# Three layer norms in two halves of four tiles, and a second attention that turns its tokens through four PSUM banks

## The chip, the cores and the metric

The kernel runs on one core of one Trainium2 chip. Its time is the device time of one launch in microseconds (us), and of several runs the median is taken. The engines are TensorE (PE; PEld is its weight load), VectorE (DVE), ScalarE (ACT), GpSimd (POOL) and SyncE, whose queue (SP) issues the DMAs. Each engine works through its own list in order; semaphores join the lists.

## The reference

Four layers in a row on x of 4 x 256 tokens and 256 channels, each a sublayer behind a layer norm with its result added to x:

```python
x = x + _L0_xattn_ref(_layernorm(x, axis=-1), ctx_2048, mask_BxSxS2_ff0, ...)
x = x + _L0_ffn_ref(_layernorm(x, axis=-1), ...)
x = x + _L1_xattn_ref(_layernorm(x, axis=-1), ctx_2048, itok_BxS_0_1023, ...)
x = x + _L1_ffn_ref(_layernorm(x, axis=-1), ...)

def _layernorm(x, axis=-1, eps=1e-05):
    m = jnp.mean(x, axis=axis, keepdims=True)
    v = jnp.var(x, axis=axis, keepdims=True)
    return (x - m) / jnp.sqrt(v + eps)
```

The first sublayer is a cross attention with quantised linear layers (16 heads of 16), the second a mixture of 8 experts, the third a cross attention over compressed queries and keys with a window of segments, and the fourth a causal grouped attention followed by 32 experts and a shared one. The change lies in the norms of the first three.

## The kernel before

x stays in SBUF as eight tiles of 128 tokens, token in the partition, 256 channels along it (`x[:, t, :]`). The program is a row of stages, each a block whose engines start together and end together at a barrier: the first attention (tiles named qa_), the first experts (f_), the second attention (la_), into whose group loop the preparation of the grouped attention (ga_) is laid, and the last experts (f_ again). Within a stage the order of each engine's work is the order in which its function is written; nothing reorders it.

The eight PSUM accumulators are `bank[0]` to `bank[7]`, 2 KB a partition each. Products in full precision are made of three matmuls on a high and a low part of each operand (`split3`, lines 84 to 86): ACT writes the rounded high part, DVE or POOL the rest.

`Norm` (line 114) is shared by the three stages. `vector_normalise` on DVE makes, for eight tiles, the statistics (L143), their aggregation (L146), one addition of epsilon over eight columns (L148), waits for the reciprocal root, and normalises the eight tiles into `xn` (L158), tile by tile with a semaphore increment each. `gpsimd_rstd` on POOL makes the root, one power of -0.5 over the eight columns (L166).

What follows the norm differs:

- First attention. DVE goes on with splits of the key and value weights (L376) and the context (L380), on which PE's first products wait, then quantises `xn`. ACT has rounded the weights (L351) and the context (L354) meanwhile.
- First experts. PE turns the tokens in four batches of two tiles each (`tensor_transpose`, L176, four transposes a batch) into two accumulators in turn; ACT copies each turned batch rounded to `h_hi` (`scalar_hi`, L182), DVE writes the rest to `h_lo` (`vector_lo`, L189), and this `h_lo` frees the accumulator for the batch after the next. Ahead of `h_hi`, ACT's list has the router weights (L1077), the work for the second attention's weights (L830, L832, L836) and the first two experts' weights (L1084). POOL waits for all eight tiles of `xn` before it splits the router weights (L1052).
- Second attention. PE first turns the keys into banks 4 and 5 (L2151), then the tokens as in the first experts, into banks 0 and 1 in turn, then computes the compressed queries: twelve matmuls of 512 columns with W_dq, two groups of six, into banks 2 and 3. ACT rounds each group (L2128), DVE writes its rest (L2142), and the stage's group loop begins behind a barrier. Banks 6 and 7 are not used before that loop. On POOL the split of W_dq (L2116) stands ahead of the power.

The last two norms (grouped attention and last experts) have code of their own and are not touched.

Of the kernel before, what the change touches and what calls it, by code (L numbers as in the profile page):

```python
# [11 lines left out]
ALU = mybir.AluOpType  # L12
# [100 lines left out]
class Norm:  # L113
# [3 lines left out]
    def __init__(self, env, tag, mem, rms_weight=None, dst=None):  # L117
        self.e, self.tag, self.rms = env, tag, rms_weight
# [3 lines left out]
        self.square = sb("square", [P, D]) if rms_weight is not None else None  # L122
        self.var_eps = sb("var_eps", [P, NT])
        self.rstd = sb("rstd", [P, NT])
        self.xn = sb("xn", [P, NT, D]) if dst is None else dst
# [5 lines left out]
    def scalar_stats(self, act):  # L131

        for t in range(NT):
            if t:
                act.wait_ge(self.s_stats, t)
            act.activation(self.square[:], self.e.x[:, t, :], ACT.Square,
                           accum_out=self.moments[:, t, 0:1]).then_inc(self.s_stats, 1)

    def vector_normalise(self, dve, kept=None):
        x = self.e.x  # L140
        if self.rms is None:
            for t in range(NT):
                dve.bn_stats(self.stats[:, t, :], x[:, t, :]).then_inc(self.s_stats, 1)  # L143
            for t in range(NT):
                dve.wait_ge(self.s_stats, t + 1)
                dve.bn_aggr(self.moments[:, t, :], self.stats[:, t, :]).then_inc(self.s_moments, 1)  # L146
            dve.wait_ge(self.s_moments, NT)
            dve.tensor_scalar(self.var_eps[:], self.moments[:, :, 1], 1e-5, None, ALU.add).then_inc(self.s_var, 1)  # L148
        else:
            dve.wait_ge(self.s_stats, NT)  # L150
            dve.tensor_scalar(self.var_eps[:], self.moments[:, :, 0], 1.0 / D, 1e-5,
                              ALU.mult, ALU.add).then_inc(self.s_var, 1)
        dve.wait_ge(self.s_rstd, 1)
        if kept is not None:
            dve.wait_ge(kept, 1)
        for t in range(NT):
            if self.rms is None:
                dve.tensor_scalar(self.xn[:, t, :], x[:, t, :], self.moments[:, t, 0:1], self.rstd[:, t:t + 1],  # L158
                                  ALU.subtract, ALU.mult).then_inc(self.s_xn, 1)
            else:  # L160
                dve.scalar_tensor_tensor(self.xn[:, t, :], x[:, t, :], self.rstd[:, t:t + 1], self.rms[:],
                                         ALU.mult, ALU.mult).then_inc(self.s_xn, 1)
# [2449 lines left out]
```

## Time and profile before

| what | us |
| --- | --- |
| median of 3 runs (1286.52 to 1289.13) | 1288.65 |
| the profiled execution, its own time | 1289.74 |
| its span in the trace | 1287.9 |
| PE busy in the span | 1169.9 |
| DVE busy in the span | 918.8 |
| ACT busy in the span | 737.8 |
| POOL busy in the span | 532.4 |

The span runs from the first to the last instruction of the profiled execution; the rest of its time lies around it. All places in the text are in us from the span's start. Sums of durations are made against this one execution and then set beside the median. A timeline row gives the start, the busy time of the merged instructions, the engine, the line and the operation with its tiles, and in brackets how long the engine had stood before and what released it; no bracket means that it had not stood.

### The profile page before, as it was taken

What the parts mean: (1) busy time and instruction counts of PE and PEld (TensorE: products, weight loads), DVE (VectorE), ACT (ScalarE), POOL (GpSimd) and SP (SyncE); (2) the same over time, 40 slices, a digit from 0 to 9 for tenths busy, and PEclk for the clock granted to TensorE, in tenths of its full rate; (3) what the DMA queues carried; (4) which work ended last, traced back from release to release, by engine and by line L of the source; (5) the groups of instructions that cost most, each with busy time, mean ns of one, the idle gap of its engine ahead of it and who ended that gap; (6) DMA issues with size and microseconds to landing.
All of it is one profiled execution on the core that took longest, in us unless ns stands there. A gap on an engine that the chain in (4) does not pass through costs nothing. (4 is left out here: it accounts for less than half of the span.)

```text
span 1287.9 us, 22855 instructions
## 1 busy us (share of the span) xinstructions
PE 1169.9 (91%) x8092; PEld 1030.4 (80%) x8094; DVE 918.8 (71%) x2553; ACT 737.8 (57%) x1825; POOL 532.4 (41%) x725
## 2 busy tenths in 40 slices
PE   4798578999699999969999999999898999999998
PEld 2666357888578878869999999999897788888887
DVE  7798755845567877678888888888896545444544
ACT  2488353333288878666777777777575333333332
POOL 0565241222056455464567565566443221222221
PEclk9899789999789999979999999999898999999999
DMA  7000011221010000113114213123220333333231
GB/s 301 2 1 2 28 48 55 82 79 45 17 72 1 2 1 2 34 36 112 38 38 131 60 38 107 38 50 66 47 59 1 107 115 115 115 115 109 97 111 62
DMA packets 32064, 81.69 MB, mean 63 GB/s; under 512 B 5448, under 2 KB 9160, under 8 KB 30672
## 3 DMA queue, kind: packets, MB, share of 16 engines
q1 hardware_dynamic: 31952, 80.24, 20.1%
q8 instruction: 65, 1.06, 0.3%
q14 instruction: 47, 0.39, 0.1%
HBM read 60.13 MB, written 1.21 MB: 48 GB/s over the span
## 5 line engine op out<-in xcount | busy, mean ns | idle before, releaser
L1058 POOL TENSOR_TENSOR f_w_lo<-f_stage,f_w_hi 128x768 fp32r<-128x768 f32 x49 | 93.4, 1906 | 322.0 <-ACT f_w_hi L1084 322.0
L1714 POOL TENSOR_TENSOR ga_prob<-ga_prob,ga_rinv 128x128 f32<-128x128 f32 (+1 forms) x256 | 121.3, 511 | 111.4 <-DVE ga_rinv L1869 111.4
L1128 ACT ACTIVATE f_act_hi<-bank 128x512 fp32r<-128x512 f32 x98 | 58.7, 599 | 174.4 <-DVE bank L1233 174.4
L84 PE MATMUL bank<-f_h_hi,f_w_hi 128*128 128x512 f32 x392 | 155.0, 395 | 0.0
L85 PE MATMUL bank<-f_h_lo,f_w_hi 128*128 128x512 f32 x392 | 154.5, 394 | 0.0
L86 PE MATMUL bank<-f_h_hi,f_w_lo 128*128 128x512 f32 x392 | 153.8, 392 | 0.0
L1229 DVE TENSOR_TENSOR f_silu_weighted<-bank,f_wb 128x512 f32<-128x512 f32 x96 | 66.3, 691 | 114.7 <-ACT bank L1120 112.6
L1782 ACT ACTIVATE ga_prob<-ga_prob,ga_nmax 128x128 f32<-128x128 f32 (+1 forms) x256 | 113.4, 444 | 20.7 <-DVE ga_nmax L91 20.7
L1721 POOL TENSOR_TENSOR ga_swap<-ga_swap,ga_sin 128x512 f32<-128x512 f32 (+1 forms) x80 | 97.4, 1229 | 47.6 <-DMA ga_swap<-ga_raw 47.0
L84 PE MATMUL bank<-f_w_hi,f_act_hi 128*128 128x256 f32 x392 | 111.0, 283 | 4.8 <-DVE f_act_lo L1235 4.8
L1235 DVE TENSOR_TENSOR f_act_lo<-bank,f_act_hi 128x512 fp32r<-128x512 f32 x98 | 67.8, 692 | 65.2 <-ACT f_act_hi L1128 65.2
L86 PE MATMUL bank<-f_w_hi,f_act_lo 128*128 128x256 f32 x392 | 110.9, 283 | 0.0
L85 PE MATMUL bank<-f_w_lo,f_act_hi 128*128 128x256 f32 x392 | 110.9, 283 | 0.0
L1120 ACT ACTIVATE bank<-bank 128x512 f32<-128x512 f32 x96 | 55.9, 582 | 82.7 <-PE bank L86 82.7
L2204 POOL TENSOR_TENSOR la_prob<-la_prob,la_rinv 128x512 f32<-128x512 f32 x64 | 66.2, 1044 | 61.9 <-DVE la_rinv L2317 61.9
L84 PE MATMUL bank<-ga_h_hi,ga_w_hi 128*128 128x256 f32 x288 | 85.8, 298 | 5.5 <-DVE ga_h_lo L1504 5.5
L84 PE MATMUL bank<-ga_T_hi 128*128 128x256 f32 x256 | 76.5, 299 | 13.4 <-DVE ga_T_lo L1864 10.0
L86 PEld LDWEIGHTS bank<-f_h_hi,f_w_lo 128*128 128x128 f32 x392 | 74.1, 189 | 16.6
L91 DVE CUSTOM_DVE_ANT_0 ga_prob<-bank,ga_causal 128x128 f32<-128x128 f32 (+1 forms) x256 | 80.6, 351 | 7.2 <-PE bank L86 6.9
L84 PEld LDWEIGHTS bank<-f_h_hi,f_w_hi 128*128 128x128 f32 x392 | 74.4, 190 | 13.1
L85 PEld LDWEIGHTS bank<-f_h_lo,f_w_hi 128*128 128x128 f32 x392 | 74.5, 190 | 12.3
L1776 ACT ACTIVATE ga_T_hi<-ga_roped 128x512 fp32r<-128x512 f32 (+1 forms) x80 | 47.1, 589 | 62.8 <-DVE ga_roped L1860 62.5
(342 smaller groups left out, 3876.0 us busy)
## 6 DMA issues: line engine op xcount, KB each, us to landing
f_wb<-f_w_rows SPq DMA_DIRECT2D x40, 512.0 KB, 4.0
f_stage<-in_f_weights SPq DMA_DIRECT2D x49, 384.0 KB, 3.0
ga_swap<-ga_raw SPq DMA_DIRECT2D x128, 128.0 KB, 2.3
ga_stage_wo<-in_ga_wo SPq DMA_DIRECT2D x4, 1024.0 KB, 7.6
ga_stage_w<-in_ga_w SPq DMA_DIRECT2D x2, 1408.0 KB, 6.1
ga_stage_w<-in_ga_w SPq DMA_DIRECT2D x2, 1152.0 KB, 5.9
la_wo<-in_la_wo SPq DMA_DIRECT2D x1, 2048.0 KB, 14.8
ga_swap<-ga_raw SPq DMA_DIRECT2D x32, 64.0 KB, 2.0
```

What stands on the lines that cost most here:

```text
L84: pe.matmul(out, ah, bh, start=start, stop=False, skip_group_check=True)
L85: pe.matmul(out, ah, bl, start=False, stop=False, skip_group_check=True)
L86: return pe.matmul(out, al, bh, start=False, stop=stop, skip_group_check=True)
L91: return dve.tensor_tensor_reduce(out, scores, mask, -1.0, LARGE, ALU.add, ALU.min, nmax)
L1058: pool.tensor_tensor(w_lo[j][:], stage[j][:], w_hi[j][:].bitcast(F32), ALU.subtract).then_inc(s_lo, 1)
L1128: act.activation(act_hi[c][:], UP[c][:], ACT.Copy).then_inc(s_ahi, 1)
L1229: dve.tensor_tensor(sgw[:], GATE[c][:], wb[r % NWB][:, c * CH:(c + 1) * CH], ALU.mult).then_inc(s_sgw, 1)
L1235: dve.tensor_tensor(act_lo[c][:], UP[c][:], act_hi[c][:].bitcast(F32), ALU.subtract).then_inc(s_alo, 1)
L1714: pool.tensor_tensor(prob[:, h, cols], prob[:, h, cols], rinv[:, h, t:t + 1].broadcast_to([P, cols.stop - cols.start]), ALU.mult).then_inc ...
L1721: pool.tensor_tensor(piece(swap, m), piece(swap, m), table(sin, m), ALU.mult).then_inc(s_sin, 1)
L1782: act.activation(prob[:, h, cols], prob[:, h, cols], ACT.Exp, scale=-1.0, bias=nmax[:, h, t:t + 1], accum_out=rsum[:, h, t:t + 1]).then_in ...
L2204: pool.tensor_tensor(prob[:, u], prob[:, u], rinv[:, u, :].unsqueeze(2).broadcast_to([P, 2, S]), ALU.mult).then_inc(s_prob, 1)
```

## The change

The statistics, aggregations and epsilon are written for tiles 0 to 3 and then for tiles 4 to 7; the power is taken over four columns, twice, and the normalising of each four tiles waits for its own power. This holds for the three users of `Norm`: first attention, first experts, second attention. In the second attention the four batches of turned tokens go to `bank[0]`, `bank[1]`, `bank[6]` and `bank[7]`, one each, so the wait for `h_lo` ahead of the third and fourth batch has no instance any more; the first experts keep two accumulators and that wait. The parameters `rms_weight`, `dst` and `kept`, which no caller used, are gone with their code; no instruction came from them.

```diff
-    def vector_normalise(self, dve, kept=None):
+    def vector_normalise(self, dve):
         x = self.e.x
-        if self.rms is None:
-            for t in range(NT):
+        for half in range(2):
+            tiles = range(4 * half, 4 * half + 4)
+            for t in tiles:
                 dve.bn_stats(self.stats[:, t, :], x[:, t, :]).then_inc(self.s_stats, 1)
-            for t in range(NT):
+            for t in tiles:
                 dve.wait_ge(self.s_stats, t + 1)
                 dve.bn_aggr(self.moments[:, t, :], self.stats[:, t, :]).then_inc(self.s_moments, 1)
-            dve.wait_ge(self.s_moments, NT)
-            dve.tensor_scalar(self.var_eps[:], self.moments[:, :, 1], 1e-5, None, ALU.add).then_inc(self.s_var, 1)
...
-        dve.wait_ge(self.s_rstd, 1)
...
+            dve.wait_ge(self.s_moments, 4 * half + 4)
+            dve.tensor_scalar(self.var_eps[:, 4 * half:4 * half + 4], self.moments[:, 4 * half:4 * half + 4, 1], 1e-5, None,
+                              ALU.add).then_inc(self.s_var, 1)
+        for half in range(2):
+            dve.wait_ge(self.s_rstd, half + 1)
+            for t in range(4 * half, 4 * half + 4):
                 dve.tensor_scalar(self.xn[:, t, :], x[:, t, :], self.moments[:, t, 0:1], self.rstd[:, t:t + 1],
                                   ALU.subtract, ALU.mult).then_inc(self.s_xn, 1)
...
     def gpsimd_rstd(self, pool):
-        pool.wait_ge(self.s_var, 1)
-        pool.tensor_tensor(self.rstd[:], self.var_eps[:], self.e.minus_half[:], ALU.pow).then_inc(self.s_rstd, 1)
+        for half in range(2):
+            tiles = slice(4 * half, 4 * half + 4)
+            pool.wait_ge(self.s_var, half + 1)
+            pool.tensor_tensor(self.rstd[:, tiles], self.var_eps[:, tiles], self.e.minus_half[:, tiles],
+                               ALU.pow).then_inc(self.s_rstd, 1)
 
     def tensor_transpose(self, pe, banks):
         for b in range(B):
             pe.wait_ge(self.s_xn, 2 * b + 2)
-            if b >= 2:
-                pe.wait_ge(self.s_lo, b - 1)
-            bank = banks[b % 2][:].rearrange("p (k t q) -> p k t q", k=KD, t=2)
+            if b >= len(banks):
+                pe.wait_ge(self.s_lo, b - len(banks) + 1)
+            bank = banks[b % len(banks)][:].rearrange("p (k t q) -> p k t q", k=KD, t=2)
...
+            turn_banks = bank[0:2] + bank[6:8]
...
-                norm.scalar_hi(act, bank[0:2], h_hi)
+                norm.scalar_hi(act, turn_banks, h_hi)
...
-                norm.vector_lo(dve, bank[0:2], h_hi, h_lo)
+                norm.vector_lo(dve, turn_banks, h_hi, h_lo)
...
-                norm.tensor_transpose(pe, bank[0:2])
+                norm.tensor_transpose(pe, turn_banks)
```

DVE's list at the start of the first attention, with its waits, before:

```order
L143 BN_STATS qa_bn_stats<-x 128x6 [waits x_loaded]
L143 BN_STATS qa_bn_stats<-x 128x6 x7
L146 BN_AGGR qa_moments<-qa_bn_stats 128x2 [waits qa_stats_done] x8
L148 TENSOR_SCALAR qa_var_eps<-qa_moments 128x8 [waits qa_moments_done]
L158 TENSOR_SCALAR qa_xn<-x,qa_moments,qa_rstd 128x256 [waits qa_rstd_done]
L158 TENSOR_SCALAR qa_xn<-x,qa_moments,qa_rstd 128x256 x7
L376 TENSOR_TENSOR qa_wkv_lo<-qa_wkvT,qa_wkv_hi 128x1024 [waits qa_hi_ready,qa_xn_ready]
```

and after the change (its lines are 7 to 12 lower):

```order
L136 BN_STATS qa_bn_stats<-x 128x6 [waits x_loaded]
L136 BN_STATS qa_bn_stats<-x 128x6 x3
L139 BN_AGGR qa_moments<-qa_bn_stats 128x2 [waits qa_stats_done] x4
L141 TENSOR_SCALAR qa_var_eps<-qa_moments 128x4 [waits qa_moments_done]
L136 BN_STATS qa_bn_stats<-x 128x6 x4
L139 BN_AGGR qa_moments<-qa_bn_stats 128x2 [waits qa_stats_done] x4
L141 TENSOR_SCALAR qa_var_eps<-qa_moments 128x4 [waits qa_moments_done]
L146 TENSOR_SCALAR qa_xn<-x,qa_moments,qa_rstd 128x256 [waits qa_rstd_done]
L146 TENSOR_SCALAR qa_xn<-x,qa_moments,qa_rstd 128x256 x3
L146 TENSOR_SCALAR qa_xn<-x,qa_moments,qa_rstd 128x256 [waits qa_rstd_done]
L146 TENSOR_SCALAR qa_xn<-x,qa_moments,qa_rstd 128x256 x3
L364 TENSOR_TENSOR qa_wkv_lo<-qa_wkvT,qa_wkv_hi 128x1024 [waits qa_hi_ready,qa_xn_ready]
```

The first wait for the root now stands behind the second half's statistics, and a second wait stands in the middle of the normalising. The first experts and the second attention have the same rows under their own names.

PE's list in the second attention from the turned keys to the first product, with its waits, before. A semaphore is printed by the first name that its number had: `qa_residual_step` is here the one that counts `h_lo`.

```order
L2151 MATMUL bank5<-ident,la_keys 128x128 x4
L176 MATMUL bank0<-ident,la_xn 128x128 [waits la_xn_ready]
L176 MATMUL bank0<-ident,la_xn 128x128 x3
L176 MATMUL bank1<-ident,la_xn 128x128 [waits la_xn_ready]
L176 MATMUL bank0<-ident,la_xn 128x128 [waits qa_residual_step,la_xn_ready]
L176 MATMUL bank1<-ident,la_xn 128x128 [waits qa_residual_step,la_xn_ready]
L84 MATMUL bank2<-la_h_hi,la_w_dq_hi 128x512 [waits qa_residual_step,la_w_dq_split]
```

and after:

```order
L2140 MATMUL bank5<-ident,la_keys 128x128 x4
L164 MATMUL bank0<-ident,la_xn 128x128 [waits la_xn_ready]
L164 MATMUL bank0<-ident,la_xn 128x128 x3
L164 MATMUL bank1<-ident,la_xn 128x128 [waits la_xn_ready]
L164 MATMUL bank6<-ident,la_xn 128x128 [waits la_xn_ready]
L164 MATMUL bank7<-ident,la_xn 128x128 [waits la_xn_ready]
L84 MATMUL bank2<-la_h_hi,la_w_dq_hi 128x512 [waits qa_residual_step,la_w_dq_split]
```

The order is the same; the third and fourth batch have other banks and one wait less, and the first product keeps its wait for the second `h_lo`.

## Rows read from the trace of the kernel before

**Rows 1.** The page, busy time of each engine and its share of the span.

```profile
PE 1169.9 (91%) x8092; PEld 1030.4 (80%) x8094; DVE 918.8 (71%) x2553; ACT 737.8 (57%) x1825; POOL 532.4 (41%) x725
```

**Rows 2.** Timeline of the first attention's start: start, busy, engine, line, operation, idle before.

```profile
5.62 2.71 DVE L143 BATCH_NORM_STATS2 qa_bn_stats<-x 128x6 f32<-128x256 f32 x8 [5.62 <-DMA x<-in_x]
...
8.24 0.63 DVE L146 BATCH_NORM_AGGREGATE qa_moments<-qa_bn_stats 128x2 f32<-128x6 f32 x8
8.90 0.17 DVE L148 TENSOR_SCALAR qa_var_eps<-qa_moments 128x8 f32<-128x8 f32 x1
9.16 1.65 POOL L166 TENSOR_TENSOR qa_rstd<-qa_var_eps,minus_half 128x8 f32<-128x8 f32 x1 [5.66 <-DVE qa_var_eps L148]
...
9.77 1.06 ACT L351 ACTIVATE qa_wkv_hi<-qa_wkvT 128x1024 fp32r<-128x1024 f32 x1 [6.00 <-DMA la_ctxT<-in_ctxT]
...
10.84 2.67 DVE L158 TENSOR_SCALAR qa_xn<-x,qa_moments,qa_rstd 128x256 f32<-128x256 f32 x8 [1.76 <-POOL qa_rstd L166]
...
13.55 1.23 DVE L376 TENSOR_TENSOR qa_wkv_lo<-qa_wkvT,qa_wkv_hi 128x1024 fp32r<-128x1024 f32 x1
...
15.96 0.79 PE L84 MATMUL bank<-qa_wkv_hi,qa_c_hi 128*128 128x512 f32 x1 [15.96 <-DVE qa_c_lo L380]
```

**Rows 3.** Timeline of the first experts' start, ACT's list up to the first h_hi.

```profile
160.36 0.42 ACT L1077 ACTIVATE f_wr_hi<-f_wr 128x256 fp32r<-128x256 f32 x1 [9.35 <-DMA f_before<-in_before]
...
163.20 1.56 ACT L1084 ACTIVATE f_w_hi<-f_stage 128x768 fp32r<-128x768 f32 x2
164.47 0.73 POOL L1052 TENSOR_TENSOR f_wr_lo<-f_wr,f_wr_hi 128x256 fp32r<-128x256 f32 x1 [2.80 <-DVE f_xn L158]
164.66 1.06 ACT L182 ACTIVATE f_h_hi<-bank 128x512 fp32r<-128x512 f32 x2
```

**Rows 4.** Timeline of the second attention up to its last split.

```profile
334.63 2.71 DVE L143 BATCH_NORM_STATS2 la_bn_stats<-x 128x6 f32<-128x256 f32 x8 [0.96 <-PEq L62]
...
335.10 0.73 POOL L2116 TENSOR_TENSOR la_w_dq_lo<-la_w_dq,la_w_dq_hi 128x256 fp32r<-128x256 f32 x1 [15.05 <-ACT la_w_dq_hi L2121]
...
338.17 1.65 POOL L166 TENSOR_TENSOR la_rstd<-la_var_eps,minus_half 128x8 f32<-128x8 f32 x1 [2.33 <-DVE la_var_eps L148]
339.85 2.68 DVE L158 TENSOR_SCALAR la_xn<-x,la_moments,la_rstd 128x256 f32<-128x256 f32 x8 [1.76 <-POOL la_rstd L166]
340.64 1.57 PEld L176 LDWEIGHTS bank<-ident,la_xn 128*128 128x128 f32 x8 [4.47 <-DVE la_xn L158]
...
342.44 0.69 DVE L189 TENSOR_TENSOR la_h_lo<-bank,la_h_hi 128x512 fp32r<-128x512 f32 x1
...
343.24 1.57 PEld L176 LDWEIGHTS bank<-ident,la_xn 128*128 128x128 f32 x8 [1.03 <-DVE la_xn L158]
...
344.87 0.78 PE L84 MATMUL bank<-la_h_hi,la_w_dq_hi 128*128 128x512 f32 x1
...
347.57 0.63 PE L84 MATMUL bank<-la_h_hi,la_w_dq_hi 128*128 128x512 f32 x1
...
348.53 0.39 PE L84 MATMUL bank<-la_h_hi,la_w_dq_hi 128*128 128x512 f32 x1
...
348.99 0.39 PE L86 MATMUL bank<-la_h_hi,la_w_dq_lo 128*128 128x512 f32 x1
...
350.04 0.69 DVE L2142 TENSOR_TENSOR la_qcT_lo<-bank,la_qcT_hi 96x512 fp32r<-96x512 f32 x1 [0.91 <-ACT la_qcT_hi L2128]
```

**Rows 5.** Single lines: the power over two and over eight columns, minimum/median/maximum in ns.

```profile
L1552 POOL TENSOR_TENSOR f_rstd<-f_var_eps,minus_half x4: 690/694/703, 925.4 to 993.7; 128x2 f32<-128x2 f32 x4
L166 POOL TENSOR_TENSOR qa_rstd<-qa_var_eps,minus_half x1: 1647/1647/1647, 9.2 to 9.2; 128x8 f32<-128x8 f32 x1
```

**Rows 6.** Timeline of the first experts' routing, where DVE and POOL work beside each other.

```profile
183.61 1.40 POOL L911 TENSOR_TENSOR la_wa_lo<-la_exact,la_wa_hi 96x256 fp32r<-96x256 f32 x2 [0.21 <-ACT la_wa_hi L852]
183.72 0.64 DVE L1193 TENSOR_SCALAR f_no_expert<-f_no_expert 128x8 f32<-128x8 f32 x1
```

**Rows 7.** Busy times by stretch: PE, PEld, DVE, ACT, POOL, granted clock, DMA share, GB/s.

```profile
358.00:362.00 4.00, 4.00 (x20) 4.00 (x21) 2.25 (x10) 3.44 (x9) 0.00 (x0) 0.53 0.53 217
```

More of the change, by code:

```diff
@@ L113, with __init__ @@
 class Norm:
-    def __init__(self, env, tag, mem, rms_weight=None, dst=None):
-        self.e, self.tag, self.rms = env, tag, rms_weight
+    def __init__(self, env, tag, mem):
+        self.e, self.tag = env, tag
         sb = lambda n, s, d=F32: env.sb(f"{tag}_{n}", s, d, mem)
@@ L121, in __init__ @@
         self.moments = sb("moments", [P, NT, 2])
-        self.square = sb("square", [P, D]) if rms_weight is not None else None
         self.var_eps = sb("var_eps", [P, NT])
         self.rstd = sb("rstd", [P, NT])
-        self.xn = sb("xn", [P, NT, D]) if dst is None else dst
+        self.xn = sb("xn", [P, NT, D])
         s = lambda n: env.sem(f"{tag}_{n}")
@@ L129, in __init__ @@
         self.s_tr, self.s_hi, self.s_lo = s("xT_in_psum"), s("xT_hi_ready"), s("xT_lo_ready")
-    def scalar_stats(self, act):
-        for t in range(NT):
[L134 to L137, printed above, removed]
-    def vector_normalise(self, dve, kept=None):
+    def vector_normalise(self, dve):
         x = self.e.x
-        if self.rms is None:
-            for t in range(NT):
+        for half in range(2):
+            tiles = range(4 * half, 4 * half + 4)
+            for t in tiles:
@@ L143, in vector_normalise @@
                 dve.bn_stats(self.stats[:, t, :], x[:, t, :]).then_inc(self.s_stats, 1)
-            for t in range(NT):
+            for t in tiles:
                 dve.wait_ge(self.s_stats, t + 1)
                 dve.bn_aggr(self.moments[:, t, :], self.stats[:, t, :]).then_inc(self.s_moments, 1)
-            dve.wait_ge(self.s_moments, NT)
-            dve.tensor_scalar(self.var_eps[:], self.moments[:, :, 1], 1e-5, None, ALU.add).then_inc(self.s_var, 1)
[L149 to L152, printed above, removed]
@@ L153, in vector_normalise @@
-        dve.wait_ge(self.s_rstd, 1)
[L154 to L157, printed above, removed]
+            dve.wait_ge(self.s_moments, 4 * half + 4)
[4 more added lines that the diff above has]
+            for t in range(4 * half, 4 * half + 4):
@@ L181, in scalar_hi @@
             act.wait_ge(self.s_tr, b + 1)
-            act.activation(hi[:, :, b * S:(b + 1) * S], banks[b % 2][:].rearrange("p (k q) -> p k q", k=KD),
+            act.activation(hi[:, :, b * S:(b + 1) * S], banks[b % len(banks)][:].rearrange("p (k q) -> p k q", k=KD),
                            ACT.Copy).then_inc(self.s_hi, 1)
@@ L188, in vector_lo @@
             cols = slice(b * S, (b + 1) * S)
-            dve.tensor_tensor(lo[:, :, cols], banks[b % 2][:].rearrange("p (k q) -> p k q", k=KD),
+            dve.tensor_tensor(lo[:, :, cols], banks[b % len(banks)][:].rearrange("p (k q) -> p k q", k=KD),
                               hi[:, :, cols].bitcast(F32), ALU.subtract).then_inc(self.s_lo, 1)
```

3 lines of the change are left out of this document (removed).

## The prediction

> **What bounds the kernel now.** I read the page first: over the whole span TensorE (PE) is busy 91% and VectorE (DVE) 71% [rows 1]. That average says nothing about the three places that the change touches, because there PE mostly stands. So I went to the timeline of each of them, in order of time, and then to the single lines whose price I needed.
>
> *First attention* [rows 2]. The reader is to see one chain on one engine after another. x lands at 5.62 us and DVE begins: eight statistics, eight aggregations, one addition of epsilon that ends at 8.90 + 0.17 = 9.07. GpSimd (POOL) starts the power -0.5 at 9.16 and takes 1.65. DVE stands for 1.76 meanwhile, then normalises eight tiles from 10.84 to 10.84 + 2.67 = 13.51. Its next work, the split of the key and value weights, follows at 13.55 without an idle bracket, so the normalising held it and not its input, which ScalarE (ACT) had ready at 9.77 + 1.06 = 10.83. PE's first product waits for DVE too, at 15.96. What ends the norm earlier starts everything behind it earlier.
>
> *First experts* [rows 3]. Here ACT sets the pace. It starts its list at 160.36 when a load lands, works through it, has the first expert's weights in hand from 163.20 to 164.76, and turns to the first h_hi (L182) at 164.66 with no idle bracket: it waited for nothing. POOL's f_wr_lo did wait 2.80 for the last normalised tile.
>
> *Second attention* [rows 4]. The same chain of DVE, POOL, DVE (334.63 to 339.85 + 2.68 = 342.53), then PE turns the first two batches (340.64), stands 1.03 until the first h_lo (342.44) frees an accumulator, turns the other two from 343.24 and starts the twelve products with W_dq at 344.87. The stage's last split, at 350.04, follows the last product at once.
>
> **The change part by part.** *Three more DVE additions and three more POOL powers.* A power over eight columns costs 1.65, over two 0.69 [rows 5]; a straight line between gives 1.01 for four, and the two rows are its bounds. A DVE addition over eight columns costs 0.17 [rows 2]; over four I take the same.
>
> *First attention.* Eight statistics take 8.24 - 5.62 = 2.62, eight aggregations 8.90 - 8.24 = 0.66 [rows 2]; half of each, and 0.17, put the first addition's end at 5.62 + 1.31 + 0.33 + 0.17 = 7.43. POOL starts 0.09 later and has the first half's factors at 8.53. DVE needs another 1.81 for the second half's, until 9.24, so the first wait is gone whole: normalising can start near 9.27. The first power lies beside statistics, which should not matter: POOL's w_dq_lo lay beside them in the second attention and cost its 0.73 [rows 4].
>
> The second power starts at 9.35, beside the normalising. Two outcomes. If both run at their price, factors come at 10.36, the first four tiles end issue at 9.27 + 1.33 = 10.60, nothing waits, and the norm ends at 9.27 + 2.67 = 11.94: 1.57 saved. If the two engines exclude each other, the sum of both is paid, 9.27 + 2.67 + 1.01 = 12.95 and some hundredths for handing over, 13.0: 0.5 saved. The rows point at exclusion: DVE's tensor_scalar on a tile in SBUF took 0.64 when it started 0.11 after a POOL subtraction [rows 6], and 0.17 for the same eight columns with POOL idle [rows 2]; it ended at 183.72 + 0.64 = 184.36, about where the first of the two subtractions, 0.70 each, ended. Normalising is the same kind of instruction. No row shows one beside a power, though. I take 0.5.
>
> The Trainium skill's page "SBUF — State Buffer", section "Who interferes with whom", speaks against this half of the change: a tensor_scalar that uses both of DVE's ports and a GpSimd instruction lock each other out, and "the other fully blocks" for the whole instruction. By that rule 0.5 is right; without it, 1.57. The trace agrees for a subtraction, with the 0.64 above; for a power no run here shows it yet.
>
> The saved time passes on: DVE works without an idle bracket past 13.55 [rows 2], and the weights for what follows are there. POOL has nothing behind the powers until the queries are scaled. No DMA is moved.
>
> *First experts.* I cost it at nothing: the same 0.5 on the norm's end (or 1.57) is covered by ACT's list, which lets h_hi begin at 164.66 whatever the norm does [rows 3]. Were that cover gone, 0.5 to 1.57 more would be saved. f_wr_lo starts earlier on POOL; nothing before 164.66 waits for it.
>
> *Second attention, the norm.* By the same sum it ends 0.5 earlier, at 342.0 instead of 342.53.
>
> *Second attention, four accumulators.* The waits for h_lo ahead of the third and fourth batch go, with their 1.03. Sixteen weight loads take 2 x 1.57 = 3.14 [rows 4]; begun between 339.1 and 340.1 (the first two tiles are normalised before or after the second power) they end by 343.2. What is late next is h_lo itself: DVE can begin it only behind its last normalising, 342.0, and two of them at 0.69 end near 343.4. There the products start, against 344.87: 1.45 saved, of which some 0.5 is the norm's and some 0.95 the banks'. The four-bank half has little on the path beyond that, because DVE, not the banks, then paces.
>
> *The clock of the products.* Before, PE ran them at 1.2 GHz until 348.0 and at 2.4 after it: a step is (347.57 - 344.87) / 6 = 0.45 at first and 0.23 at last [rows 4]. The twelve took 348.99 + 0.23 - 344.87 = 4.35. All at 1.2 GHz would be 5.4, all at 2.4 some 2.8. PE's turns and products now form one run of work instead of two with a gap of 1.03, and a longer one ahead of the products; I take 3.6, between the ends and nearer to the row as it was: 0.75 saved, with 1.05 lost and 1.55 saved as bounds. Behind the products stand a copy and a split, unchanged.
>
> *Sum.* 0.5 + 0 + 1.45 + 0.75 = 2.7. The profiled execution took 1289.74 (span 1287.9 and 1.8 around it), so 1287.0; it lay 1.09 above the median of the three runs, 1288.65, so against that median **1285.9**. A measurement of this kernel can tell about 0.2%, 2.6 us, from no change; the three runs alone spread over 2.6.
>
> **The rivals.**
> *A: no exclusion.* The power computes long on few numbers and may leave DVE's ports alone. For it: no row shows the pair; against it: rows 6. Both norms end 1.57 earlier. In the second attention the turns start at 339.1, the first two h_lo end near 342.5 and the products start there: 2.35 saved, and 0.7 for the clock. 1.57 + 2.35 + 0.7 = 4.6: **1284.0**.
> *B: slower, by the clock.* After the second attention's preparation PE enters its main loop at 1.2 GHz; the granted clock is still 0.53 from 358 to 362 [rows 7]. If the shorter preparation makes PE enter so that the rise comes later, each us of PE's work before it costs half a us. With the products at their lower bound, 0.5 + 1.45 - 1.05 = 0.9 is saved, so the loop must stay low for 2 us of work longer to lose it, 7 us longer to be seen; 10 us longer gives 1288.65 - 0.9 + 5 = **1292.8**. Against it: the loop's own work raised the clock before and is not changed.
> *C: the banks move the wait and the clock pays nothing.* PE starts earlier but the rise stays where it was in time, so the earlier steps are all of the dear kind. Then 0.5 + 1.45 less up to 1.05, about 1.4: **1287.2**, no change that can be told. For it: the step price halved at one moment, 348.0, in mid run. That the change does not do what it says is excluded: the order of instructions has the new rows.
>
> **How the numbers follow.** My forecast has 0.55, A 0.28, C 0.11, B 0.06. The forecast's own range, 1284.9 to 1287.0, comes from the clock's bounds halved and the spread of medians. The range over the cases reaches to A's time less 0.8 and to C's plus 0.5: 1283.2 to 1287.7. Faster by over 0.2% means below 1286.07: somewhat over half of the forecast (0.31) and nearly all of A (0.26) make 0.57; slower is B less its mild half and some noise, 0.05; the rest, 0.38, is within 0.2%.
>
> **What would show it.** Right: DVE has no 1.76 ahead of the normalising in any of the three norms; among the eight normalising steps of the first and second attention one takes about 1 us more than its 0.41, or the second power takes well over 1.0; PE has no 1.03 between the turns; the products start 1.2 to 1.7 earlier after the stage's start; the first experts' h_hi starts as long after its stage's start as before. Wrong: all eight steps at 0.41 and the second power near 1.0 (then A); a first experts stage shorter by 0.5 or more; twelve products that take 4.35 or longer (then C); a main loop that runs long at the low clock (then B); a power over four columns that costs 1.65.

## The result and the profile after

The changed kernel takes 1280.99 us in the median of 19 runs (1275.34 to 1288.6), the kernel before 1287.36 in 19 runs beside them (1283.09 to 1293.43): a ratio of 0.9945, 95% interval 0.993 to 0.996, that is 5 to 9 us faster. The ratio isn't the quotient of the medians, which lie 6.37 apart; the means, 1281.21 and 1288.22, lie 7.0 apart. Two later measurements gave 0.9957 (0.9938 to 0.9976) and 0.9962 (0.9943 to 0.9981). The forecast of 1285.9 was too small a gain: the time lies below its range, and below the 1283.2 that the range over the cases reaches. Of the 4.9 between forecast and time, 1.29 is the starting point, since the kernel before has 1287.36 in 19 runs and had 1288.65 in three; the rest is gain.

The profiled execution of the changed kernel took 1286.15 us, span 1284.4; only two of its 19 runs took longer, so its end says little and its stages much. The page, busy time of each engine, answers to [rows 1]:

```profile
PE 1166.2 (91%) x8094; PEld 1029.0 (80%) x8094; DVE 920.3 (72%) x2556; ACT 737.6 (57%) x1825; POOL 534.7 (42%) x728
```

No engine has less work. PE's busy time is 3.7 lower for the same matmuls, at a mean granted clock of 0.964 instead of 0.960 in the profiled execution; what else is gained lies in waits. *First attention*, timeline, answers to [rows 2]:

```profile
5.68 1.41 DVE L136 BATCH_NORM_STATS2 qa_bn_stats<-x 128x6 f32<-128x256 f32 x4 [5.68 <-DMA x<-in_x]
...
7.65 1.01 POOL L153 TENSOR_TENSOR qa_rstd<-qa_var_eps,minus_half 128x4 f32<-128x4 f32 x1 [4.15 <-DVE qa_var_eps L141]
...
9.27 2.83 DVE L146 TENSOR_SCALAR qa_xn<-x,qa_moments,qa_rstd 128x256 f32<-128x256 f32 x8
9.44 1.24 POOL L153 TENSOR_TENSOR qa_rstd<-qa_var_eps,minus_half 128x4 f32<-128x4 f32 x1 [0.78 <-DVE qa_var_eps L141]
12.14 1.23 DVE L364 TENSOR_TENSOR qa_wkv_lo<-qa_wkvT,qa_wkv_hi 128x1024 fp32r<-128x1024 f32 x1
...
14.55 0.79 PE L84 MATMUL bank<-qa_wkv_hi,qa_c_hi 128*128 128x512 f32 x1 [14.55 <-DVE qa_c_lo L368]
```

DVE's wait of 1.76 is gone: the normalising has no idle bracket. It starts at 9.27 with the second power beside it, and takes 2.83 where it took 2.67. The first key/value product comes 14.55 - 5.68 = 8.87 us after x lands; before it was 15.96 - 5.62 = 10.34. So 1.47 is saved here, not 0.5. The next line takes the eight steps singly (minimum, median and maximum in ns):

```profile
L146 DVE TENSOR_SCALAR qa_xn<-x,qa_moments,qa_rstd x8: 406/407/412, 9.3 to 11.7; 128x256 f32<-128x256 f32 x8
```

No step is lengthened. The 0.16 that the eight take longer fits a wait of the fifth for the second power: four steps are issued by 9.27 + 2.67 / 2 = 10.60, the power ends at 9.44 + 1.24 = 10.68, and handing over takes some hundredths.

*First experts*, timeline of ACT's list, answers to [rows 3]:

```profile
157.26 0.42 ACT L1065 ACTIVATE f_wr_hi<-f_wr 128x256 fp32r<-128x256 f32 x1 [8.51 <-DMA f_before<-in_before]
...
161.56 1.06 ACT L170 ACTIVATE f_h_hi<-bank 128x512 fp32r<-128x512 f32 x2
```

From the landing that starts the list to the first h_hi it is 161.56 - 157.26 = 4.30, as before (164.66 - 160.36), and h_hi has no idle bracket: in this execution the list still paces. The way from this stage's start to the second attention's is 176.61 and was 178.15, so one of the prediction's signs of being wrong came in this pair; e2, e8 and e11 take it up.

*Second attention*, timeline, answers to [rows 4]:

```profile
330.69 1.40 DVE L136 BATCH_NORM_STATS2 la_bn_stats<-x 128x6 f32<-128x256 f32 x4 [0.96 <-PEq L62]
...
334.28 2.84 DVE L146 TENSOR_SCALAR la_xn<-x,la_moments,la_rstd 128x256 f32<-128x256 f32 x8
334.45 1.25 POOL L153 TENSOR_TENSOR la_rstd<-la_var_eps,minus_half 128x4 f32<-128x4 f32 x1 [0.77 <-DVE la_var_eps L141]
335.07 3.68 PE L164 MATMUL bank<-ident,la_xn 128*128 128x128 f32 x16 [2.43 <-DVE la_xn L146]
...
337.03 1.36 DVE L177 TENSOR_TENSOR la_h_lo<-bank,la_h_hi 128x512 fp32r<-128x512 f32 x2
...
338.54 0.76 PE L84 MATMUL bank<-la_h_hi,la_w_dq_hi 128*128 128x512 f32 x1
...
340.38 0.57 PE L85 MATMUL bank<-la_h_lo,la_w_dq_hi 128*128 128x512 f32 x1
340.78 0.40 PE L86 MATMUL bank<-la_h_hi,la_w_dq_lo 128*128 128x512 f32 x1
...
342.17 0.39 PE L86 MATMUL bank<-la_h_hi,la_w_dq_lo 128*128 128x512 f32 x1
...
344.59 0.47 PE L84 MATMUL bank<-la_wa_hi,la_qcT_hi 96*128 96x512 f32 x1 [2.03 <-PEq L2093]
```

All sixteen turns stand in one row without the 1.03 between them. The first W_dq product comes 338.54 - 330.69 = 7.85 after the stage's start instead of 344.87 - 334.63 = 10.24: 2.39 saved. The step still halves in mid run (0.43 to 0.23, about 340.7); the twelve take 342.17 + 0.23 - 338.54 = 3.86 instead of 4.35.

The marks of all profiles are in this table, since the time of the whole program hides them. The stretches are s1, from x landed to the first key/value product; s2, from there to the second attention's start; s3, from that start to the first W_dq product; s4, from the same start to ACT's first copy of the grouped attention's weights (ga_w_hi), inside the group loop; s5, from the first statistic of the grouped attention's norm to the end of the span. Between the points where s4 ends and s5 begins every profile has 141.3 to 141.4.

| kernel | ratio, 95% interval | s1 | s2 | s3 | s4 | s5 |
| --- | --- | --- | --- | --- | --- | --- |
| before | | 10.34 | 318.67 | 10.24 | 34.96 | 776.94 |
| before, again (e11) | | 10.35 | 316.43 | 10.24 | 33.61 | 776.59 |
| changed | 0.9945, 0.993 to 0.996 | 8.87 | 316.14 | 7.85 | 31.50 | 780.91 |
| changed, again (e8) | 0.9957, 0.9938 to 0.9976 | 8.87 | 317.77 | 7.85 | 31.56 | 776.96 |
| changed, third (e10) | 0.9962, 0.9943 to 0.9981 | 8.87 | 316.72 | 7.85 | 31.49 | 776.95 |
| e1, halves in first attention | 0.9986, 0.9967 to 1.0004 | 8.87 | 317.59 | 10.24 | 34.94 | 776.90 |
| e2, halves in first experts | 0.9989, 0.9973 to 1.0004 | 10.34 | 316.40 | 10.22 | 35.10 | 776.91 |
| e3, second attention's part | 0.9968, 0.9949 to 0.9986 | 10.35 | 318.21 | 7.84 | 31.40 | 776.90 |
| e4, all halves, two accumulators | 0.9959, 0.9944 to 0.9975 | 8.87 | 315.66 | 8.76 | 31.68 | 780.38 |
| e5, four accumulators alone | 0.9981, 0.9965 to 0.9998 | 10.34 | 316.73 | 9.48 | 33.00 | 778.15 |
| e6, W_dq subtraction late | one execution | 8.86 | 315.67 | 8.01 | 31.43 | 780.34 |
| e7, turns added in PE's pauses | 0.9947, 0.9928 to 0.9965 | 8.86 | 316.83 | 7.76 | 29.12 | 776.21 |
| e9, the same again | 0.995, 0.9933 to 0.9967 | 8.87 | 317.65 | 7.76 | 29.13 | 779.55 |

The stretches s1 and s3 repeat within some hundredths in every profile with the same code. s2 and s5 don't: s5 is 776.2 to 777 or 778 to 781, and s2 moves over 3 us, and in both the profiles with whole and with halved norms overlap. Four profiles have the second attention's code of before (before, e11, e1, e2): their s4 is 34.96, 33.61, 34.94 and 35.10.

### The profile page after: what moved, and what is told of

The parts are those of the page before. It is cut to its first block and busy times, and to the rows that moved or that the text cites. A ratio compares the mean times of both kernels' runs of the same rounds, so it can differ in the third digit from the quotient of the medians.

```text
span 1284.4 us, 22861 instructions
## 1 busy us (share of the span) xinstructions
PE 1166.2 (91%) x8094; PEld 1029.0 (80%) x8094; DVE 920.3 (72%) x2556; ACT 737.6 (57%) x1825; POOL 534.7 (42%) x728
```

## The experiments

The diffs are against the changed kernel. In e1 to e5 `Norm` takes a number of parts, 1 (the norm whole, as before) or 2, and `turn_banks` is `bank[0:2]` where two accumulators are meant.

**e1, halves in the first attention alone.**

```diff
-            norm = Norm(env, "qa", prep)
+            norm = Norm(env, "qa", prep, 2)
...
-        norm = early or Norm(env, tag, mem)
+        norm = early or Norm(env, tag, mem, 1)
...
-            norm = Norm(env, "la", prep)
+            norm = Norm(env, "la", prep, 1)
...
-            turn_banks = bank[0:2] + bank[6:8]
+            turn_banks = bank[0:2]
```

> Halves in the first attention's norm alone; the other two norms whole, two accumulators in the second attention. Theory T (the two engines overlap in the norm, and the shorter stand of PE keeps its clock up besides): from x landing to PE's first product 8.9 us as after the change (10.3 before), and from x landing to the group loop's first turn 34.8 (37.7 before), because the second group of key and value products no longer falls into a low stretch; against the kernel before 1.5 to 3 us faster. Rival L (the clock's place in the one execution was chance): 8.9 for the first, but 36.2 or more for the second, and 1.5 faster. Rival E (the engines exclude each other, as I predicted): 9.9 and 0.5 faster.

Measured: 1287.0 against 1288.2, ratio 0.9986 (0.9967 to 1.0004). s1 is 8.87, so the exclusion of power and normalising falls here a second time: 1.47 of the norm's time goes and stays gone. The time alone could not have told that; its interval holds 1.5 us and none. From x landing to the group loop's first turn it is 35.70, between T's 34.8 and L's 36.2. T's second half is not borne out: the granted clock is 0.50 from 24.8 to 31.6, and the second group of key and value products starts inside, at 28.7. The five profiles with this norm whole have 36.0 to 37.7 on that way, the eight with halves 34.75 to 35.8, so the 1.47 is not lost again before the loop.

**e2, halves in the first experts alone.**

```diff
-            norm = Norm(env, "qa", prep)
+            norm = Norm(env, "qa", prep, 1)
...
-        norm = early or Norm(env, tag, mem)
+        norm = early or Norm(env, tag, mem, 2)
...
-            norm = Norm(env, "la", prep)
+            norm = Norm(env, "la", prep, 1)
...
-            turn_banks = bank[0:2] + bank[6:8]
+            turn_banks = bank[0:2]
```

> Halves in the first experts' norm alone. Theory T: nothing on the path, since ACT's list lets the first h_hi begin; from the stage's first statistics to h_hi 7.5 to 8.2 us as before, by when the loads land, and the time within 1 us of the kernel before. Rival F (the first experts gave 1.5 of the gain, as the one pair of traces has it: 178.15 before, 176.61 after, from this stage's start to the next): 1.5 us faster and about 176.6 for that stretch.

Measured: 1288.44 against 1288.2, ratio 0.9989 (0.9973 to 1.0004). From ACT's f_wr_hi to its first h_hi it is 4.30, as before; from f_wr_hi to the second attention's start 174.75, before 174.27; from the stage's start to there 177.50, not F's 176.6. So no gain of F's size is seen. s2's 316.40 is lower than in the first profile of before, but the second profile of before has 316.43 with the norm whole.

ACT's cover is not whole, though. In e11, with the norm whole, the load landed 2.6 after the stage's start instead of 3.9, and ACT was ready before the tokens were turned:

```profile
158.18 0.42 ACT L1077 ACTIVATE f_wr_hi<-f_wr 128x256 fp32r<-128x256 f32 x1 [8.10 <-DMA f_before<-in_before]
...
161.01 1.57 ACT L1084 ACTIVATE f_w_hi<-f_stage 128x768 fp32r<-128x768 f32 x2
162.71 0.60 ACT L182 ACTIVATE f_h_hi<-bank 128x512 fp32r<-128x512 f32 x1
```

The first h_hi stands 0.13 (162.71 less 161.01 + 1.57) and comes 4.53 behind f_wr_hi, where all other profiles have 4.30 or 4.31. Where that load lands 2.6 to 2.75 after the stage's start, the fourth and last h_hi begins 10.62 or 10.63 after it with the norm whole (e1, e3, e11) and 10.38 to 10.48 with halves (e2, e4, e6, e7, e8). In such executions the halves win some 0.2 here, which is less than the scatter behind it.

**e3, the second attention's part alone** (halves and four accumulators).

```diff
-            norm = Norm(env, "qa", prep)
+            norm = Norm(env, "qa", prep, 1)
...
-        norm = early or Norm(env, tag, mem)
+        norm = early or Norm(env, tag, mem, 1)
```

> Halves and four accumulators in the second attention alone. Theory T: from the stage's start to the first product with W_dq 7.85 us (10.24 before), to the loop's first product 13.9 (16.8 before); 2.4 to 3.5 faster. Rival E (exclusion): first product at 8.8, 1.5 to 2.2 faster. Rival G (the gain of the whole change sits in this stage and in the loop behind it): 5 us or more faster by this part alone.

Measured: 1284.67, ratio 0.9968 (0.9949 to 0.9986), 4.1 us of 1288. s3 is 7.84 and s4 31.40, and the loop's first product comes 13.8 after the stage's start: T's marks hold, and E's 8.8 falls. The time can't tell T from G, since its interval, 1.8 to 6.6 us, holds both; the marks give 3.56 against the first profile of before and 2.21 against e11. Most of the change's gain is here, and it doesn't need the first attention's.

**e4, three norms in halves, two accumulators.**

```diff
-            turn_banks = bank[0:2] + bank[6:8]
+            turn_banks = bank[0:2]
```

> All three norms in halves, but two accumulators in the second attention. Theory T: the first product with W_dq starts some 8.7 us after the stage's start, between the 10.24 of before and the 7.85 of after, so the four accumulators are worth 0.8 there; against the kernel before some 5 us faster, against the changed kernel about 1 slower. Rival D (DVE paces, the banks give nothing beyond the norm): 7.9 to 8.1 and the time of the changed kernel. Rival W (the wait for h_lo grows by what the norm saves): 9.5 or more.

Measured: 1283.42, ratio 0.9959 (0.9944 to 0.9975). The timeline of PE and DVE in the second attention shows the accumulator's wait come back in a smaller size:

```profile
334.50 1.97 PE L165 MATMUL bank<-ident,la_xn 128*128 128x128 f32 x8 [2.43 <-DVE la_xn L146]
336.46 1.36 DVE L178 TENSOR_TENSOR la_h_lo<-bank,la_h_hi 128x512 fp32r<-128x512 f32 x2
...
337.30 1.94 PE L165 MATMUL bank<-ident,la_xn 128*128 128x128 f32 x8 [0.83 <-DVE la_h_lo L178]
...
338.89 0.78 PE L84 MATMUL bank<-la_h_hi,la_w_dq_hi 128*128 128x512 f32 x1
```

PE stands 0.83 for h_lo, and the first product comes 338.89 - 330.13 = 8.76 after the stage's start, 0.91 later than with four accumulators. That is T's 8.7; D's 8.1 and W's 9.5 fall. Yet s4 is 31.68 against 31.50: of the 0.91 only 0.18 is left at ga_w_hi. The products start later and so more of them run at 2.4 GHz; from the first product to the loop's first it is 5.58 against 6.05. So beside halved norms the accumulators gave back most of what they win in this one profile; e6, whose first product is 0.16 late, has an s4 of 31.43. That it is always so is not shown, since s4 has moved by over 1 us without any edit (before and e11).

**e5, four accumulators alone.**

```diff
-            norm = Norm(env, "qa", prep)
+            norm = Norm(env, "qa", prep, 1)
...
-        norm = early or Norm(env, tag, mem)
+        norm = early or Norm(env, tag, mem, 1)
...
-            norm = Norm(env, "la", prep)
+            norm = Norm(env, "la", prep, 1)
```

> The change's four accumulators alone: all three norms whole as before. Theory K (the second attention's 2.39 us of fixed gain is 1.48 from the halves and 0.91 from the accumulators, and the two need not each other): PE's second run of turnings follows the first at once, the first W_dq product comes 3.3 to 3.6 us after the turnings begin (before 4.23, after 3.47) and 9.3 to 9.6 us after the stage's start (before 10.24), so about 0.9 earlier; time 1286.5 to 1288 if before is at 1288. Rival P (VectorE's normalising and its h_lo set the start of the products, and the accumulators only move PE's wait): PE's 1.03 pause goes but the first product stays at 10.1 to 10.3 after the stage's start; time as before. On the clock: theory L2 (the length of the low stretches in this stage follows how early the normalised tiles come) expects them at 13.7 + 10.2 as in every whole-norm profile; rival: 10.2 + 6.8 as with the halves.

Measured: 1284.85 against 1288.13, ratio 0.9981 (0.9965 to 0.9998), a shorter time than the 1286.5 to 1288 that K gave; K's 0.9 lies in the interval. PE and DVE in the second attention:

```profile
338.65 3.46 PE L165 MATMUL bank<-ident,la_xn 128*128 128x128 f32 x16 [4.94 <-DVE la_xn L146]
340.45 1.53 DVE L178 TENSOR_TENSOR la_h_lo<-bank,la_h_hi 128x512 fp32r<-128x512 f32 x2
...
342.12 0.47 PE L84 MATMUL bank<-la_h_hi,la_w_dq_hi 128*128 128x512 f32 x1
```

K's marks hold: sixteen turns in one run, the first product 3.47 after the turns begin and 342.12 - 332.64 = 9.48 after the stage's start. P falls. L2 falls too: the norms are whole, and the low stretches are 6.8 and 10.2 long. The products ran at 2.4 GHz from the first on (0.47 for it, 0.23 a step behind it).

**e6, W_dq's subtraction behind both powers.**

```diff
             def _(pool):
+                norm.gpsimd_rstd(pool)
                 pool.wait_ge(s_wdq, 1)
                 pool.tensor_tensor(w_dq_lo[:], w_dq[:], w_dq_hi[:].bitcast(F32), ALU.subtract).then_inc(s_wdq, 1)
-                norm.gpsimd_rstd(pool)
```

> The changed kernel with GpSimd's W_dq subtraction put behind both powers of the second attention's norm, so that an ordinary 128x256 subtraction of GpSimd lies beside VectorE's normalising steps. It tells whether the exclusion that I forecast (one of the two engines stands while the other reads or writes) is absent there altogether, or absent only for the power. Theory S (only the power shares; a subtraction excludes): one of the normalising steps behind the second power reads about 0.6 to 0.8 us longer than 0.35, or the subtraction reads 1.2 us or more instead of 0.69. Rival N (neither excludes the normalising, whose one input of 256 columns leaves room): eight steps within 2.9 us in sum and the subtraction at 0.7. In both the low half of W_dq arrives after it is wanted or just before, which the first product of that half shows.

Measured, single steps and timeline:

```profile
L146 DVE TENSOR_SCALAR la_xn<-x,la_moments,la_rstd x8: 400/406/670, 333.8 to 336.4; 128x256 f32<-128x256 f32 x8
```

```profile
333.75 3.09 DVE L146 TENSOR_SCALAR la_xn<-x,la_moments,la_rstd 128x256 f32<-128x256 f32 x8
333.93 1.25 POOL L153 TENSOR_TENSOR la_rstd<-la_var_eps,minus_half 128x4 f32<-128x4 f32 x1 [0.77 <-DVE la_var_eps L141]
...
335.00 0.72 POOL L2106 TENSOR_TENSOR la_w_dq_lo<-la_w_dq,la_w_dq_hi 128x256 fp32r<-128x256 f32 x1
```

One step of eight reads 0.67 instead of 0.41, and the eight take 3.09 instead of 2.84; with the subtraction elsewhere the longest step is 0.41. So a subtraction of POOL does hold up a normalising step, and the power, beside which four steps ran, does not. That is S, at less than half its price: 0.26 and not 0.6 to 0.8. Part of the reason is in the rows: the fifth step has its factors only when the second power ends, at 333.93 + 1.25 = 335.18, and by then the subtraction has run since 335.00, so of its 0.72 some 0.5 is left. Why the step loses only half of that is not shown; it ends 0.15 behind the subtraction. N, with its 2.9, falls. The subtraction was done long before the first product that reads it; s3 grew by 0.16.

**e7, turns added in PE's pauses.** Their results are not read. In the first attention they also bring one more wait, for `s_qs`.

```diff
                 keys_values(range(6, NT))
+                pe.wait_ge(s_qs, 2)
+                for _n in range(24):
+                    pe.transpose(bank[4][:, 0:P], ones[:], env.ident[:])
...
                     last.then_inc(s_kTp, 1)
+                for _n in range(10):
+                    pe.transpose(bank[3][:, 0:P], keys[:, _n % 8, :], env.ident[:])
                 norm.tensor_transpose(pe, turn_banks)
...
                     last.then_inc(s_qcp, 1)
+                for _n in range(12):
+                    pe.transpose(bank[0][:, 0:P], keys[:, _n % 8, :], env.ident[:])
```

> The changed kernel with turnings into unused accumulators added on TensorE, whose results nobody reads: 24 behind the first attention's last key/value products, 10 between the keys' turnings and the norm's turnings of the second attention, 12 behind its W_dq products. Nothing else is moved. Theory C (about 3 of the 7 us that the change gained are granted clock in the stretches behind TensorE's pauses, and a busy TensorE keeps it): the low stretches at 40.4 (10.2 long) and 347.6 (6.8) go or shrink, and that at 330.5 ends earlier, so that the norm's turnings and the W_dq products run partly at full clock; each low stretch removed is worth 1 to 3 us, the time 1277 to 1280 if the changed kernel is at 1281. Rival Q (the clock falls where it does whatever is run in these pauses, or the clock of these stretches is off the path): low stretches as in the changed kernel, time within 0.2% of it, or longer by what the added turnings delay (up to 1 us).

Measured: 1280.22, with the changed kernel at 1282.34 beside it; ratio to before 0.9947 (0.9928 to 0.9965), which overlaps the changed kernel's. PE's timeline in the second attention:

```profile
333.15 1.98 PE L2146 MATMUL bank<-ident,la_keys 128*128 128x128 f32 x10
335.80 1.30 PE L164 MATMUL bank<-ident,la_xn 128*128 128x128 f32 x8 [0.66 <-DVE la_xn L146]
...
339.19 0.47 PE L84 MATMUL bank<-la_h_hi,la_w_dq_hi 128*128 128x512 f32 x1 [0.63 <-DVE la_h_lo L177]
...
341.80 0.40 PE L86 MATMUL bank<-la_h_hi,la_w_dq_lo 128*128 128x512 f32 x1
```

Eight turns take 1.30 where e4's take 1.97, and all products run at 2.4 GHz: the twelve take 341.80 + 0.23 - 339.19 = 2.84 instead of 3.86, and s4 is 29.12, 2.4 less than in the changed kernel. The low stretches behind the stage's start are 3.4 and 3.4 long instead of 10.2 and 6.8. Busy times of the three stretches of 10 us from the stage's start (PE, PEld, DVE, ACT, POOL, then the granted clock, DMA share and GB/s), of the kernel before, of the changed one and of e7:

```profile
334.63:344.63 10.00, 5.26 (x23) 4.37 (x24) 7.39 (x27) 3.02 (x6) 2.38 (x2) 0.50 0.00 1
344.63:354.63 10.00, 7.53 (x21) 5.23 (x19) 4.78 (x10) 3.14 (x6) 0.14 (x1) 0.67 0.23 73
354.63:364.63 10.00, 9.06 (x42) 7.50 (x42) 5.96 (x26) 6.10 (x16) 3.01 (x4) 0.64 0.55 211
```

```profile
330.69:340.69 10.00, 7.57 (x29) 6.62 (x30) 9.53 (x32) 3.98 (x7) 2.99 (x3) 0.50 0.01 2
340.69:350.69 10.00, 5.74 (x23) 4.07 (x23) 4.42 (x13) 3.79 (x7) 1.45 (x2) 0.84 0.50 176
350.69:360.69 10.00, 8.59 (x48) 7.31 (x48) 5.78 (x28) 7.76 (x22) 5.16 (x6) 0.82 0.27 106
```

```profile
331.43:341.43 10.00, 8.55 (x44) 7.03 (x45) 9.86 (x32) 4.57 (x8) 2.99 (x3) 0.84 0.00 1
341.43:351.43 10.00, 7.32 (x38) 5.68 (x37) 4.46 (x12) 4.28 (x7) 1.45 (x2) 0.84 0.62 214
351.43:361.43 10.00, 8.60 (x62) 7.18 (x61) 6.95 (x31) 8.95 (x26) 5.42 (x6) 0.99 0.17 70
```

The granted clock goes from 0.50, 0.67, 0.64 through 0.50, 0.84, 0.82 to 0.84, 0.84, 0.99. C holds for the stage, and Q falls there. In the first attention the low stretch of 10.2 at 40.4 became one of 3.4 at 44.5, but another execution of the changed kernel (e8) has 6.8 there without added turns, so that is not shown to be theirs.

**e8, the changed kernel again.** No edit.

> The changed kernel once more, for a second profile of it and for its time beside the runs of this call. Theory M (fixed: 1.47 us earlier in the first attention, 2.39 in the second; the rest of the gain is clock that varies between executions): both stage marks again within 0.1 us (first key/value product 8.87 after x lands, first W_dq product 7.85 after the stage's start), low stretches placed otherwise, time 1280 to 1283 if before is at 1288. Rival F (the rest comes from the first experts): their stretch from start to the second attention's start, 178.15 before and 176.61 after, again 1 us or more below that of before where the low stretches in it are alike.

Measured: 1282.34 against 1288.13, ratio 0.9957 (0.9938 to 0.9976). s1 and s3 to the hundredth, as M has it. The first experts' stretch is 177.71 against 178.15 and 176.61, and 176.95 in the second profile of before: F falls.

**e9, e7 again, and e10, the changed kernel a third time.** No edits.

> The kernel with turnings added in TensorE's pauses once more, beside the changed kernel in the same call. Theory C: again the low stretches of the second attention are 3.4 + 3.4 long instead of 10.2 + 6.8 and the way from its start to the first ga_w_hi copy of ScalarE is 29.1 us instead of 31.5; time 1 to 2.4 us below the changed kernel's of this call. Rival Q2 (what the stage gains is lost later in the program, as some profiles show 780.4 instead of 776.9 from the grouped attention's start to the end): stage again 29.1, time within 0.6 us of the changed kernel's.

> The changed kernel a third time. Theory M2 (the fixed gains are 1.47 us up to the first key/value product and 3.5 us from the second attention's start to the first ga_w_hi copy, 4.9 in sum; everything else differs between executions of either kernel): 8.87 and 31.4 to 31.6 again, and a ratio to the kernel before whose interval holds 0.9962, that is 4.9 us. Rival R (a further fixed gain of about 2 us in the first experts or the loops): the interval lies below 0.9962 once more, and the rest of the marks (first experts from the router copy to the second attention's start, second attention's loop, grouped attention to the end) stand below those of before.

Measured: e9 1282.52, e10 1283.08, before 1288.59; ratios 0.995 (0.9933 to 0.9967) and 0.9962 (0.9943 to 0.9981). s4 is 29.13 again, so the added turns shorten that stage by 2.4 in both profiles. In the time they are 0.56 below the changed kernel here and 2.12 below it in e7 and e8; the intervals overlap each time. The means lie further apart: 1280.67 and 1282.63 for e7 (6 runs) and e8 (10), 1281.83 and 1283.99 for e9 and e10 (12 each). So it is likely, but not shown, that the stage's gain reaches the end; s5, 779.55 in e9's profile, is where it can be lost (Q2). The interval of e10 holds 0.9962, as M2 has it.

**e11, the kernel before again.** No edit.

> The kernel before once more, for a second profile. Theory M2: first key/value product 10.34 us after x lands and 34.95 to 35.1 from the second attention's start to the first ga_w_hi copy, as in the first profile; the way from the second key/value group to the query products either 2.8 or 4.2 to 4.7, since both values occur with whole and with halved norms. Rival R: these vary by more than 0.2 us without any change, so that they are no fixed gains.

Measured: one execution of 1285.86. s1 is 10.35 and s3 10.24 as in the first profile. s4 is 33.61 and not 34.96: R is right on this mark. From the first W_dq product to the loop's first it is 5.98 (6.54 in the first profile), from there to ga_w_hi 17.39 (18.18): the clock behind the product start differs between executions of the same code.

## Why the prediction missed

**The step that failed is the exclusion**, "0.5" for the first attention's norm and the 0.5 of it in the second attention. I took a power beside the normalising for what [rows 6] show of a subtraction: the sum of both was to be paid. All eight steps run at their old length beside the power, 1.47 is saved in the first attention, and e4 puts the halves of the second attention at 10.24 - 8.76 = 1.48 at the first product. e6 shows that the row was rightly read, and wrongly carried over: a subtraction does hold a step up. The trace of before has it more plainly, in a tensor_scalar of DVE that takes 0.22 and twice took 1.87, beside a subtraction of 768 columns (its single line, then POOL's row at the first of the two):

```profile
L884 DVE TENSOR_SCALAR la_bias<-la_bias x8: 214/220/1872, 225.5 to 256.3; 128x256 bf16<-128x256 bf16 x8
...
225.16 2.08 POOL L1058 TENSOR_TENSOR f_w_lo<-f_stage,f_w_hi 128x768 fp32r<-128x768 f32 x1 [6.58 <-ACT f_w_hi L1084]
```

So the pair of engines does not decide alone; POOL's instruction does too. The power differs from the subtractions in its operation and in its width (4 columns, not 256 or 768), and no run separates the two.

The power did not go free: the second one took 1.24 against 1.01 for the first, and in each of the 24 halved norms profiled it ends 0.04 behind the fourth step, so it may have been kept waiting by these steps or merely slowed. One of the prediction's signs of being right, a second power well over 1.0, thus came in part. This 0.23 makes the fifth step wait, at a price of 0.16 over the eight steps, so less was saved than the 1.57 of no exclusion.

The Trainium skill's page "SBUF — State Buffer", section "Who interferes with whom", has a DVE instruction that uses both ports and a GpSimd instruction lock each other out, the later one waiting for the whole of the earlier. For a subtraction the trace agrees that a step is held (0.67 against 0.41 in e6, 1.87 against 0.22 in L884). For a power over four columns it doesn't, with four steps at 0.41 beside its 1.24. That the normalising steps use both ports is not shown, but e6 shows that they can be held. The measurement decides.

The other steps:

- *Durations.* The power over four columns was put at 1.01 and took 1.01 beside the statistics; the trace of before had a direct row, the grouped attention's power over four columns (L1470, 1.02 four times, three of them beside DVE instructions that take one input from an accumulator and kept their usual 0.68). The normalising was to start near 9.27 and did.
- *First experts, nothing.* Nearly as costed: no gain that e2 could tell. But the cover does not hold "whatever the norm does": e11 waits there with the whole norm, and some 0.2 is won by the halves where the load lands early.
- *Second attention, products 1.45 earlier.* 2.39, of which 1.48 is the halves and 0.91 the accumulators (forecast 0.5 and 0.95). The accumulators' term was sized well at the first product, but little of it is left behind: e4 and the changed kernel differ by 0.18 at ga_w_hi.
- *Clock of the products, 0.75.* 4.35 - 3.86 = 0.49 against the first profile of before. I had counted nothing behind them; s4 less s3 falls from 24.72 to 23.65, so 1.07 in all against that profile, and the loop's entry (18.18 to 17.60) is over half of it. Against e11 (23.37, its twelve products in 3.62) nothing is gained behind the start of the products, and 0.28 is lost. In e1 and e2, with the old code there, it is 24.70 and 24.88, so three of four such profiles show this gain.

*The sum as it ran.* 1.47 + 2.39 = 3.86 is there in every profile with the change against every one without it. With the clock behind the products it is 1.47 + 34.96 - 31.50 = 4.93, against e11 1.47 + 33.61 - 31.50 = 3.58; e1 and e2 (34.94 and 35.10) stand by the first. The three measurements, 0.9945, 0.9957 and 0.9962 of some 1288, are 7.1, 5.5 and 4.9 us. Against the first profile of before the parts follow the same sums: e3 3.6 by its s4 and 4.1 by its ratio, e4 4.75 and 5.3, e5 2.0 and 2.4.

*The rivals.* A, no exclusion, is what happened in the two norms: 1.57 + 2.35 + 0.7 was its sum, and 1.47, 2.39 and 1.07 came, the last against three of the four profiles of the old code. Its time, 1284.0, is still 3.0 too long, by the 1.29 of the starting point and by what stays open below. Its chance of 0.28 was too low, because a row of another operation was given the weight of a row of this one. B fell: the loop's low stretch was 6.8 long, against 10.2 in the first profile of before and 6.8 in e11, and never longer. C fell for the change as a whole, though its mechanism, an earlier start that is paid with more steps at the low clock, is what ate most of the accumulators' 0.91 in e4's comparison.

*What stays open.* The first measurement's 7.1 is some 2 us above the 4.93, which lies just outside its interval; the others are within 1 of it. s2 and s5 vary by 1.6 to 4 us between executions of the same kernel, and one to three profiles each can't say whether the change shifts how often the longer ones come. The first experts' stretch averages 177.6 in the five profiles with that norm whole and 177.0 in the eight with halves, each within 1.8: a gain of half a us there is neither shown nor excluded.

## What to carry to other kernels

Before a contention seen between two operations is charged to a third, look for a row of the third itself: here a subtraction held a normalising step and a power of 1 us on four columns held none. That such a power reads and writes for a small part of its time would explain it, but is not shown. A wait on a slow scalar step is well split in two where the first half's result lets work begin that lasts as long as the second half's step. And a saving just ahead of products at the low clock is to be followed to a mark well behind them: accumulators worth 0.91 at the first product were worth 0.18 some 20 us later, in the one pair of profiles that compares them.

## What the hardware showed that I had not expected

The second power beside the normalising took 1.24 to 1.25 in each of the three stages against 1.01 to 1.02 for the first, which lay beside statistics. With turns whose results nobody reads, 10 ahead of the norm's turns and 12 behind the products, the granted clock of the 10 us from the second attention's start was 0.84 instead of 0.50, and they shortened the way to ga_w_hi from 31.5 to 29.1 in two profiles of two. The same code, without any edit, showed 34.96 and 33.61 from the second attention's start to ga_w_hi, with the start of the products at 10.24 in both: the difference lies behind it, where the granted clock differed.
